# Order of the score, transpose and key-path work in a latent-attention batch loop

## The diff under test

Four orders of issue change; no instruction is added or removed. On TensorE the key-path piece goes from ahead of a unit's transposes to behind them. On VectorE the low part of the rotary queries goes from behind the normalisation to ahead of the masking. On ScalarE the high part of the context two batches ahead goes from unit 2 to unit 1, and the distances for the mask from unit 3 to unit 2. GpSimd follows: the context's low part in unit 1, and the mask in unit 3, one batch earlier than before.

```diff
@@ -3270,11 +3270,11 @@
 
         def batch(b, q, more, two_more):
             for m in range(4):
-                if m == 0 and more and not (isinstance(b, int) and b == 0):
-                    self.make_mask(c, pool, b + 1, 1 - q)
+                if m == 3 and two_more:
+                    self.make_mask(c, pool, b + 2, q)
                 if more:
                     self.low_latent_queries(c, pool, b + 1, m)
-                if m == 2 and two_more:
+                if m == 1 and two_more:
                     self.context_low(pool, b + 2)
         batches(pool, batch)
         self.steps(pool, last_step)
@@ -3477,8 +3477,6 @@
         turned = self.turned(c)
         for m in range(4):
             i = b * 4 + m
-            if more:
-                self.pe_piece(c, pe, b + 1, 1 - q, m)
             wait(pe, self.s("turned_01"), i)
             for pair in range(2):
                 pe.wait_ge(self.s("normalised"), i * 4 + 2 * pair + 2)
@@ -3489,6 +3487,8 @@
                         mm = pe.transpose(c.psum[0:z - a, 4 + t, g * S:(g + 1) * S], self.probs[:, g, a:z],
                                           c.identity[0:S, 0:S])
             mm.then_inc(self.s("t_units"), 1)
+            if more:
+                self.pe_piece(c, pe, b + 1, 1 - q, m)
             if m < 3:
                 self.pe_scores(c, pe, b, q, m + 1)
             elif more:
@@ -3666,9 +3666,9 @@
             c.apart(act)
             act.activation(into, c.psum[:, 6, 0:4 * S].rearrange("p (g s) -> p g s", g=4), ACT.Copy).then_inc(
                 self.s("o_copied"), 1)
+            if two_more and m == 1:
+                self.act_context(act, b + 2)
             if two_more and m == 2:
-                self.act_context(act, b + 2)
-            if two_more and m == 3:
                 self.act_distance(c, act, b + 2)
             self.high_output(c, act, b, m)
 
@@ -3827,14 +3827,13 @@
             dve.tensor_copy(turned[0:n, 2, :], c.psum[0:n, 6, 0:4 * S]).then_inc(self.s("turned_2"), 1)
             if more:
                 self.dve_piece(c, dve, b + 1, 1 - q, m)
+                self.low_rotary_queries(c, dve, b + 1, m)
             if m < 3:
                 self.dve_mask(c, dve, b, q, m + 1)
             elif more:
                 self.dve_mask(c, dve, b + 1, 1 - q, 0)
             if m < 3 or more:
                 self.dve_normalise(c, dve, i + 1)
-            if more:
-                self.low_rotary_queries(c, dve, b + 1, m)
             if more and m == 2:
                 self.low_rotary_keys(dve, b + 1, 1 - q)
             if not more and m == 3:
```

## What the kernel has to compute

```python
def _L0_xattn_ref(q, kv, seg_id, W_kvc, W_dq, W_uq, W_qr, W_uk, W_kr, W_uv, W_o):
    ...
    kv_c = kv @ W_kvc
    q_c = q @ W_dq
    q_nope = (q_c @ W_uq).reshape(b, lq, H, HD).transpose(0, 2, 1, 3)
    q_rope = (q_c @ W_qr).reshape(b, lq, H, R).transpose(0, 2, 1, 3)
    k_nope = (kv_c @ W_uk).reshape(b, lk, H, HD)
    v = (kv_c @ W_uv).reshape(b, lk, H, HD)
    k_rope = kv_c @ W_kr
    q_rope = _rope(q_rope, lq)
    k_rope = _rope(k_rope, lk)
    scale = 1.0 / np.sqrt(HD + R).astype(np.float32)
    scores = (jnp.einsum('bhqd,bkhd->bhqk', q_nope, k_nope) + jnp.einsum('bhqr,bkr->bhqk', q_rope, k_rope)) * scale
    k_ids = jnp.arange(lk)[None, None, :]
    qs = seg_id[:, :, None]
    good = (k_ids <= qs) & (k_ids >= qs - LOOKBACK)
    scores = jnp.where(good[:, None, :, :], scores, NEG)
    attn = jax.nn.softmax(scores, axis=-1)
    out = jnp.einsum('bhqk,bkhd->bqhd', attn, v).reshape(b, lq, H * HD)
    return out @ W_o
```

## Baseline

| | |
|---|---|
| time, median of 3 | 2296.49 us (2292.27 to 2300.32) |
| the profiled execution | 2296.49 us, span 2294.7 us |
| PE busy | 2057.6 us (90%) |
| DVE busy | 1063.0 us (46%) |
| ACT busy | 908.4 us (40%) |
| POOL busy | 488.5 us (21%) |
| mean granted TensorE clock | 0.953 |

### Profiler output for the unedited kernel

How to read it: one execution, slowest core, us unless ns; L and a number is a source line. 1 busy time by engine, 2 the same in 40 slices (tenths; PEclk the granted TensorE clock), 3 DMA queues, 4 the chain that set the end, 5 groups by cost and what they waited for, 6 DMA issues and landing times.

```text
span 2294.7 us, 39249 instructions
## 1 busy us (share of the span) xinstructions
PE 2057.6 (90%) x14719; PEld 1664.1 (73%) x14719; DVE 1063.0 (46%) x2401; ACT 908.4 (40%) x1738; POOL 488.5 (21%) x358
## 2 busy tenths in 40 slices
PE   7989999877986989977789999899978999899996
PEld 6967776865455878864577777799968999755554
DVE  5556666643123355688526666322332555511111
ACT  3356666332213454576635545322233322222221
POOL 3323331312323111000221110223241110023332
PEclk8999999998997999989989999999989999999998
DMA  3200000326233111131110000222220000489995
GB/s 121 77 14 27 26 27 29 96 100 222 92 111 128 42 65 64 42 145 41 37 37 32 27 14 2 70 65 58 70 73 23 27 26 1 150 266 316 326 317 147
DMA packets 90860, 203.68 MB, mean 89 GB/s; under 512 B 9198, under 2 KB 14418, under 8 KB 88594
## 3 DMA queue, kind: packets, MB, share of 16 engines
q1 hardware_dynamic: 80562, 174.82, 23.4%
q0 software_dynamic: 10144, 26.75, 4.4%
HBM read 183.84 MB, written 19.53 MB: 89 GB/s over the span
## 4 chain that ended last, share of the span: by engine, by line
PE 68%; DMA 11%; DVE 10%; ACT 6%; issue 4%; POOL 1%; SPq 0%; DVEq 0%; ACTq 0%; POOLq 0%
PE psum L106 15%; PE psum L107 14%; PE psum L109 14%; DMA l3f_sum_dram<-l3f_y,l3f_rows 8%; PE psum L887 3%; PE psum L3503 3%; PE psum L3471 2%; PE psum L2699 2%; PE psum L3489 2%; PE psum L2122 1%; PE psum L913 1%; PE psum L2349 1%; PE psum L2714 1%; DVE l2x_highest L2204 1%; PE psum L1531 1%
## 5 line engine op out<-in xcount | busy, mean ns | idle before, releaser
L1531 PE MATMUL psum<-l3f_gate_up,l3f_x_turned 128*128 128x352 f32 x496 | 153.5, 463 | 0.8 <-ACT l3f_x_turned L1590 0.8
L1531 PEld LDWEIGHTS psum<-l3f_gate_up,l3f_x_turned 128*128 128x128 f32 x496 | 92.6, 192 | 47.8 <-issue 1.2
L2163 ACT ACTIVATE l2x_probs<-psum,l2x_shift 100x361 f32<-100x361 f32 x128 | 64.9, 559 | 97.3 <-DVE l2x_shift L2208 96.1
L106 PE MATMUL psum<-xn_hi,l2f_w_gu_hi 128*128 128x400 f32 x256 | 90.6, 354 | 8.8 <-ACT l2f_silu L588 4.8
L1806 POOL TENSOR_TENSOR l2x_ctx_lo<-l2x_ctx_raw,l2x_ctx_hi 128x1448 fp32r<-128x1448 f32 x8 | 26.3, 3285 | 324.8 <-ACT l2x_ctx_hi L1814 324.7
L3642 ACT ACTIVATE l0x_probs<-l0x_probs,l0x_lowest 100x361 f32<-100x361 f32 x128 | 75.2, 588 | 42.5 <-DVE l0x_lowest L3806 42.4
L107 PE MATMUL psum<-xn_lo,l2f_w_gu_hi 128*128 128x400 f32 x256 | 89.4, 349 | 0.0
L1506 POOL DMA_INDIRECT l3f_sum_dram<-l3f_y,l3f_rows x31 | 49.2, 1587 | 180.9 <-DMA l3f_sum_dram<-l3f_y,l3f_rows 146.6
L1616 DVE TENSOR_TENSOR l3f_h<-l3f_silu,psum 128x352 f32<-128x352 f32 x31 | 16.2, 521 | 151.1 <-ACT l3f_silu L1603 119.8
L1557 PE MATMUL psum<-l3f_down,l3f_h_turned 128*128 128x512 f32 x186 | 85.1, 593 | 0.9 <-DVE l3f_h_turned L1622 0.9
L2378 ACT ACTIVATE ln_squares<-l1x_clipped,l1x_key_shift,l1x_key_scale 128x400 f32<-128x400 f32 (+1 forms) x96 | 62.3, 712 | 54.0 <-DVE l1x_clipped L2417 54.0
(11 more groups left out here) (539 smaller groups left out, 6140.8 us busy)
## 6 DMA issues: line engine op xcount, KB each, us to landing
l3f_gate_up<-in_slabs_dram SPq DMA_DIRECT2D x31, 1280.0 KB, 8.0
l3f_down<-in_slabs_dram SPq DMA_DIRECT2D x31, 512.0 KB
l0x_w_raw<-in_slabs_dram SPq DMA_DIRECT2D x52, 256.0 KB, 2.7
l0f_weights<-in_slabs_dram SPq DMA_DIRECT2D x8, 1536.0 KB
l1x_piece<-in_bit_w_dram SPq DMA_DIRECT2D x8, 1024.0 KB, 6.5
l1f_raw<-in_bit_w_dram SPq DMA_DIRECT2D x8, 1024.0 KB, 9.0
l2f_raw_gu<-in_slabs_dram SPq DMA_DIRECT2D x32, 256.0 KB, 2.6
l3f_down<-in_slabs_dram SPq DMA_DIRECT2D x31, 192.0 KB
```

Of the source, the lines that this page charges most:

```text
L106: pe.matmul(outs[i], weight_hi, moving[i][0], start=first, stop=False)
L1531: mm = pe.matmul(c.psum[:, bank + x, 0:self.INNER], self.x_turned[:, t % 2, k, :], self.gate_up[:, q, at:at + self.INNER], start=k == 0, s ...
L2163: act.activation(self.probs[:, m % 2, g, :], c.psum[0:S, g, 0:C], ACT.Exp, bias=self.shift[:, g:g + 1], scale=self.SCALE).then_inc(self.s( ...
```

## Timing with the edit

New time over old: 1.0111, so slower.

The changed kernel takes 2324.35 us (median of 4, 2320.27 to 2325.73) against 2298.4 us (median of 4): a ratio of 1.0111, 95% interval 1.0086 to 1.0137. That is slower, but by 26 us where the sum said 10. The profiled execution took 2321.26 us, its span 2319.4. The kernel before was timed anew beside each group of runs, and its median then lay between 2291.68 and 2298.4 us, so that kernels are compared by their ratios to it.

The account below looks back on a forecast made before the run. The prediction took TensorE to bound the first stage's batch loop. Seven batches at 1.67 us more gave 11.7 us; with 1.63 us off at the start the sum was +10.1 us: 2306.3 us, range 2300.5 to 2311.5.

Parts of the forecast that it names:

- the sum: Whole kernel: seven batches at 1.67 us more each, 11.7 us, against 1.63 us off at the start: +10.1 us.
- TensorE bounds the loop, so only its waits count: First stage's batch loop: TensorE, busy 240.99 of 243.00 us, is the bound; reordering counts only through its waits.
- The piece covered a wait, and without it each unit ends its transposes about 1.6 us after the value product: Each unit's transposes: 1.63 us from product to end without the piece; four units cost 6.52 us instead of 4.85.
- One unit's 1.63 us leaves the path at the start: Loop start: first transposes run while the first piece waits for GpSimd's 3.29 us subtraction, saving 1.63 us.
- The moved work of VectorE, ScalarE and GpSimd lies in idle time, since those engines are busy two thirds or less: Batch loop: the moved work fits in these engines' idle time and shortens nothing beyond the 0.51 us copy.

## Afterwards

### Why the direction was right and the size wrong

**Main cause.** The changed kernel is 26 us slower, where the forecast was 10.1 and at most 15; 24.7 us of it lie in the profiled batch loop of the first stage. The loss has two parts.

The larger one, 14.5 us, lies in the interval from the value product of unit 2 to that of unit 3, in six batches (9.7 us, twice 11.2, instead of 7.6 to 7.9). It comes mainly from one collision: the change moved GpSimd's 3.31 us context subtraction, which reads SBUF, beside a VectorE addition that reads both operands from SBUF. The addition took 2.95 us instead of 0.54, and the masking, the softmax and TensorE's transposes waited behind it. With GpSimd's subtraction alone put back in its old unit, 12.8 of these 14.5 us were gone. With only the context and mask work moved, the kernel took 1.0058 times the kernel before (1.004 to 1.0077); with that addition taking one operand from PSUM as well, 1.0007 (0.9987 to 1.0027). With the addition freed in the same way in the changed kernel, 10.8 of the 14.5 us went, and 3.7 stayed: VectorE's rotary subtraction, which the change had put ahead of the masking, was then held up in its place (2.06 us; 0.36 when free).

The other 10.2 us come from TensorE's new order; with that order alone the ratio was 1.0053 (1.0033 to 1.0072) and the loop 10.3 us longer.

The Trainium skill, "SBUF — State Buffer", section "Who interferes with whom", says that a "DVE instruction with two SBUF inputs contends with a GpSimd instruction that reads SBUF". The same section of the Trainium skill says that one with at most one SBUF input, outside the two-port modes, does not. The section "Summary: rules for kernel authors" of the same page of the Trainium skill adds that the second one to issue is blocked until the first finishes. The addition here agrees in each point: with two SBUF operands it began 0.75 us behind GpSimd's subtraction, took 2.95 us and ended 0.39 us behind it, and with one it took 0.54 us.

**TensorE bounds the loop, so only its waits count.** Right for the kernel before: 2.0 us without a matmul in 238.5. It also hid the danger, since a busy share says nothing of how much an instruction of another engine may stretch.

**The piece covered a wait, and without it each unit ends its transposes about 1.6 us after the value product.** The mechanism is right. The last batch of the kernel before has no pieces and so showed the new order beforehand: 1.63 us. An ordinary unit of the changed kernel showed 1.71. The sum said 1.67 us more for each batch; with TensorE's order alone a batch took 1.5 to 1.7 us more (33.2 against 31.6 in batch 1). By the intervals of the single units it was less even: the transposes of units 0, 1 and 2 cost 0.65, 0.4 and 0.5 us more, where the sum said 0.57, 0.31 and 0.46, and those of unit 3, whose old time was assumed, cost nothing more, where it said 0.33.

**One unit's 1.63 us leaves the path at the start.** Wrong in sign. The first transposes had a wait of their own: in the changed kernel the normalisation let the two halves start at 147.65 and 148.61, so the first piece began at 149.14 instead of 147.40, and the first value product at 154.81 instead of 154.12. With TensorE's order alone the first value product came at 156.74. The granted clock between 142 and 158 us was 0.78 there, 0.95 in the changed kernel and 0.87 in the kernel before, so part of these differences is the clock's. The end of GpSimd's subtraction had been read, but not the end of the first normalisation. It is partly luck, then, that the forecast of 10.1 us lies so near the 10.3 that the order alone cost in the loop: seven whole batches were put at 11.7, which was too much, and the start took off 1.63, which it did not give. (Added to 2296.49 us the sum gives 2306.6; the 2306.3 that was written is 0.3 less.)

**The moved work of VectorE, ScalarE and GpSimd lies in idle time, since those engines are busy two thirds or less.** This is the step that failed, and the error lies almost wholly in it: 14.5 us where it said none. It took durations from the kernel before as fixed, and asked of each engine whether it had time, not what ran beside what. The rows to ask were there: GpSimd's subtraction (3.29 us) was one of those shown, and the operands of VectorE's instructions stand in every timeline row. The rotary subtraction failed the same test. Ahead of the masking it waits for a ScalarE copy that comes right behind the one for which GpSimd's query subtraction waits, and so it runs beside GpSimd; its median rose from 358 to 922 ns. Its price depended on its neighbours: with the context work in its old place, it added 4.7 us to the loop.

**The clock.** The forecast had none in it. In two of the six batches the interval from unit 2 to 3 was 11.2 us instead of 9.7. Here is one of the two in the changed kernel (stretch, length, busy us (instructions) of TensorE, its weight loads, VectorE, ScalarE and GpSimd, granted clock, DMA):

```profile
242.80:244.50 1.70, 0.00 (x0) 0.00 (x0) 1.64 (x7) 1.70 (x8) 0.00 (x0) 1.00 0.56 232
244.50:246.00 1.50, 1.30 (x9) 0.94 (x10) 1.26 (x4) 1.05 (x4) 0.18 (x1) 1.00 0.00 0
246.00:248.00 2.00, 2.00 (x12) 1.95 (x11) 0.65 (x2) 1.39 (x3) 1.92 (x2) 0.54 0.00 0
248.00:249.00 1.00, 1.00 (x6) 0.54 (x4) 0.56 (x2) 0.41 (x2) 0.92 (x2) 0.50 0.00 0
```

TensorE had run no matmul for 1.7 us; it went on at the full clock, and then the clock fell from 2.4 to 1.2 GHz, and the batch lost 1.5 us more. So about 3 of the 14.5 us stand with a lowered clock. That the gap brought it is inferred: with TensorE's order alone, where the longest gap in the loop was 0.34 us, the clock there stayed at 1.00. But the other four batches of the changed kernel had gaps of 1.72 to 1.81 us and no such fall, and with the context and mask work alone moved one of six gaps of only 0.8 to 0.9 us was followed by one (the interval of 10.8 us). What decides it was not tried.

### What to carry to other kernels

Before moving an instruction into an engine's idle time, list what will run beside it, and look at where both read. Here a VectorE instruction with two SBUF operands that started behind a long GpSimd instruction, which read SBUF too, lasted until that one was done, and it showed in the profile as a long instruction (2.95 us), not as a wait. Where the meeting can't be avoided, try to leave one operand in PSUM; with the context and mask work alone moved, that took 10 us off the loop (248.6 to 238.4). Look then at what comes next on VectorE, as it may be held up instead. And where a kernel's last iteration already runs in the order that a change would give to all of them, its chain of waits prices the order well.

### What was not expected of the hardware

- One VectorE addition of 128x362 elements took 0.54 us or 2.95 us, by where its operands lay and what ran beside it. GpSimd lost little: its context subtraction took 3.31 us beside the held addition and 3.32 beside the freed one, and its query subtraction right behind took 1.32 to 1.34 us instead of 1.05.
- The hold passes on: with the addition freed in the changed kernel, the next instruction with two SBUF operands was held to the end of GpSimd's (2.06 us, from 1.20; 0.36 when free).
- With GpSimd's context subtraction back in unit 2, a VectorE multiplication by one value for each partition, with one SBUF tile as its input, was stretched beside it as well: two of them took 1.2 to 1.3 us instead of 0.73.
- A gap of 1.7 to 1.8 us on TensorE was followed in two of six batches by a granted clock of 0.50 to 0.54, worth 1.5 us, at the next transposes and scores.
